# Attention probabilities turned by TensorE, with PSUM evictions on VectorE and ScalarE, in a fused layer on eight cores

**Profile.** How to read it: one execution, slowest core, us unless ns; L and a number is a source line. 1 busy time by engine, 2 the same in 40 slices (tenths; PEclk the granted TensorE clock), 3 DMA queues, 4 the chain that set the end, 5 groups by cost and what they waited for, 6 DMA issues and landing times.

```text
span 6145.4 us, 61028 instructions; the slowest of 8 cores (5944.4 to 6145.4 us)
## 1 busy us (share of the span) xinstructions
PE 4062.6 (66%) x20994; PEld 2311.7 (38%) x20994; DVE 2349.0 (38%) x3416; ACT 2120.8 (35%) x2389; POOL 1072.0 (17%) x699
## 2 busy tenths in 40 slices
PE   4799995321556666669969994333433443899998
PEld 2334442110334444434424441111211111677776
DVE  5455553210355566623328883222223222010111
ACT  4433321321455455536553342333333333000000
POOL 0001114988600000000001112222222222000000
PEclk8778886555676778779989997666766676999999
DMA  4266654999987779886758885234243323522221
GB/s 155 93 192 215 219 165 110 220 180 153 213 145 140 140 147 164 152 199 236 257 186 270 273 274 174 104 134 135 108 135 119 133 108 134 206 77 78 93 93 55
DMA packets 830944, 980.50 MB, mean 160 GB/s; under 512 B 661776, under 2 KB 711216, under 8 KB 777776
## 3 DMA queue, kind: packets, MB, share of 16 engines
q1 hardware_dynamic: 755136, 681.86, 43.3%
q0 software_dynamic: 75504, 294.72, 15.7%
HBM read 632.47 MB, written 201.36 MB: 136 GB/s over the span
## 4 chain that ended last, share of the span: by engine, by line
PE 41%; DMA 19%; issue 8%; SPq 7%; ACT 7%; DVE 6%; DVEq 5%; POOL 4%; ACTq 3%; POOLq 0%
PE pM L1343 14%; PE pPr L485 11%; SPq L589 5%; DMA at<-at_sc 4%; POOL ga L1281 4%; PE pO L1095 4%; DMA wch<-w2T 4%; PE pO L642 3%; PE pS L622 3%; DMA w2t_sc<-tern 3%; PE pV L393 2%; PE pF L910 2%; DVE sneg L690 2%; DVEq L1125 2%; DMA atT<-atok 2%
## 5 line engine op out<-in xcount | busy, mean ns | idle before, releaser
L1095 PE MATMUL pO<-wob,at 128*128 128x512 bf16 x2048 | 515.1, 416 | 882.7 <-DMA at<-at_sc 881.0
L642 PE MATMUL pO<-v_km,PT 128*128 128x129 bf16 x4352 | 461.8, 271 | 834.3 <-ACT atok L710 521.1
L910 PE MATMUL pF<-w1b,xq1b 128*128 128x512 fp8e4 x4096 | 910.9, 386 | 107.6 <-DVE abuf L941 62.1
L721 ACT ACTIVATE Pp<-sneg,nmx 128x128 bf16<-128x128 f32 (+15 forms) x512 | 615.4, 1203 | 879.8 <-DVE sneg L690 878.0
L1343 PE MATMUL pM<-w2r,x2q 128*128 128x512 fp8e4 x4096 | 886.8, 379 | 37.6 <-DMA w2r<-w2t_sc 37.5
L690 DVE TENSOR_SCALAR_CACHE_REDUCE sneg<-pS 128x1024 f32<-128x1024 f32 (+7 forms) x512 | 506.0, 990 | 892.5 <-PE pS L630 593.1
L1343 PEld LDWEIGHTS pM<-w2r,x2q 128*128 128x128 bf16 x4096 | 698.4, 171 | 225.8 <-issue 40.7
L642 PEld LDWEIGHTS pO<-v_km,PT 128*128 128x128 bf16 x4352 | 370.0, 123 | 949.3 <-issue 944.2
L485 PE MATMUL pPr<-xn_fm,wpr 128*128 128x512 bf16 x2560 | 673.8, 437 | 30.5 <-ACT wpr L466 30.5
L1095 PEld LDWEIGHTS pO<-wob,at 128*128 128x128 bf16 x2048 | 211.9, 105 | 1173.2 <-issue 982.4
L910 PEld LDWEIGHTS pF<-w1b,xq1b 128*128 128x128 bf16 x4096 | 405.4, 99 | 612.8 <-issue 175.1
(11 more groups left out here) (139 smaller groups left out, 4255.6 us busy)
## 6 DMA issues: line engine op xcount, KB each, us to landing
wch<-w2T SPq DMA_DIRECT2D x128, 1024.0 KB, 7.7
w1a<-w1T SPq DMA_DIRECT2D x128, 512.0 KB, 4.5
wch<-w1T POOLq DMA_DIRECT2D x64, 1024.0 KB, 10.6
h_sc<-abuf POOLq DMA_DIRECT2D x32, 2048.0 KB, 13.2
at<-at_sc SPq DMA_DIRECT2D x64, 1024.0 KB, 11.8
ga<-h_sc SPq DMA_DIRECT2D x32, 2048.0 KB, 7.8
wst<-wkq SPq DMA_DIRECT2D x80, 512.0 KB, 4.5
xq_sc<-x2st POOLq DMA_DIRECT2D x32, 1024.0 KB, 4.3
```

The costliest lines, as they stand in the source:

```text
L642: ins = t.matmul(pO2[p % 2][:, (i % 2) * 129: (i % 2) * 129 + 129], PT[i % NP][:, kt * 128:(kt + 1) * 128], v_km[:, vb:vb + 129], start=(k ...
L721: s.activation(Pp[i % NP][:, 0:n], sneg[i % 3][:, 0:n], AF.Exp, scale=-1.0, bias=nmx[:, col:col + 1]).then_inc(S("f_exp"), 1)
L910: ins = t.matmul(pF[u % 4][:, nb * 512:(nb + 1) * 512], xq1b[:, qt * D + dc * 128: qt * D + (dc + 1) * 128], w1b[bp % 2][:, dc * 1024 + nb ...
L1095: ins = t.matmul(pO[u % 4][:], at[u % 3][:, h * 128:(h + 1) * 128], wob[db % 2][:, h * 512:(h + 1) * 512], start=(h == 0), stop=(h == 31))
```

**Starting point.**

| | us |
|---|---|
| median of three runs | 6114.12 |
| lowest, highest | 6113.69, 6275.08 |
| profiled execution, its own time | 6146.91 |
| its span, slowest core | 6145.4 |
| PE busy in the span | 4062.6 (66%) |
| DVE busy | 2349.0 (38%) |
| ACT busy | 2120.8 (35%) |
| POOL busy | 1072.0 (17%) |
| attention matmuls L642, first to last start | 1024.3 to 2674.6 |

**Computes.**

```python
xn = layernorm(x)                       # per core: [2048, 2048]
# attention: 32 query heads, 8 key/value heads, head size 128
q, k = rope(q), rope(k)
scores = einsum('bhqd,bhkd->bhqk', q, repeat(k, 4)) / sqrt(128)
attn = softmax(where(causal, scores, min))
s = einsum('bhqk,bhkd->bhqd', attn, repeat(v, 4)) @ W_out.T
# feed-forward with ternary weights, 2048 -> 8192 -> 2048
h = layer_norm(gelu(silu(bitlinear158(xn, w1, b1))))
g = silu(bitlinear158(h, w2, b2))
y = x + s * g
```

**Change tried.** The probabilities of a row are turned by TensorE against an identity, 128x128 at a time, into one of two new bf16 PSUM tiles `pP`, three rows (`LT`) behind the scores. Each turned chunk is copied to `PT`: by ScalarE for the second chunk of a long row and for the short rows of odd number, by VectorE otherwise. The score tiles `pS` go from three to two, `Pp` from seven buffers to five, `PT` from seven to four, and `LAG` from six to five. In the order of TensorE the chunks of scores and of turns alternate, then comes the multiplication with the values. ScalarE scales an output pair ahead of an exponential, where it did so behind one. SyncE keeps the transposes of the outputs `atok`.

```diff
-NP, LAG = 7, 6
+NP, NPT, LT, LAG = 5, 4, 3, 5
...
-    pS = [pst(p3, f"pS{j}", [128, 1024], F32) for j in range(3)]
+    pS = [pst(p3, f"pS{j}", [128, 1024], F32) for j in range(2)]
+    pP = [pst(p3, f"pP{j}", [128, 1024], BF16) for j in range(2)]
...
+    def on_act(i, c):
+        return c == 1 if n_chunks(i) == 2 else i % 2 == 1
...
     def F_sync(s):
...
-        for i in range(NR):
-            qt = rows[i][0]
-            n = (qt + 1) * 128
-            s.wait_ge(S("f_exp"), i + 1)
-            if i >= NP:
-                s.wait_ge(S("f_av"), i - NP + 1)
-            s.dma_start_transpose(
-                out=PT[i % NP][:, 0:n].rearrange("p (k q) -> p k q", q=128),
-                in_=Pp[i % NP][:, 0:n]).then_inc(S(f"f_pt{i % NP}"), 16)
...
+        for g in range(NG + 1):
+            if g < NG:
+                at_turn(g)
+            if g >= 1:
+                at_store(g - 1)
+            if g % 8 == 6 and g // 8 + 2 < NT:
+                q_load(g // 8 + 2)
...
     def F_pe(t):
...
+        def turn(i, c):
+            tc = ch0[i] + c
+            t.wait_ge(S("f_exp"), i + 1)
+            if tc >= 2:
+                turn_evicted(t, tc - 2)
+            for j in range(width(i, c) // 128):
+                o = c * 1024 + j * 128
+                ins = t.transpose(pP[tc % 2][:, j * 128:(j + 1) * 128],
+                                  Pp[i % NP][:, o:o + 128], identb[:])
+            ins.then_inc(S("f_tr"), 1)
...
-        for i in range(NR):
-            scores(i)
-            if i == LAG:
-                t.wait_ge(S("f_wr"), 1)
-            if i >= LAG:
-                attend(i - LAG)
-        for i in range(NR - LAG, NR):
-            attend(i)
+        t.wait_ge(S("f_wr"), 1)
+        for i in range(NR + LAG):
+            j, b = i - LT, i - LAG
+            for c in range(2):
+                if i < NR and c < n_chunks(i):
+                    scores(i, c)
+                if 0 <= j < NR and c < n_chunks(j):
+                    turn(j, c)
+            if b >= 0:
+                attend(b)
...
     def F_vec(v):
...
+        for i in range(NR + LAG):
+            j, b = i - LT, i - LAG
+            if i < NR:
+                drop(i, 0)
+            if 0 <= j < NR:
+                turned(j)
+            if i < NR and n_chunks(i) == 2:
+                drop(i, 1)
+            if b >= 0 and b % 2 == 1:
+                recip(b // 2)
...
     def F_act(s):
+        def turned(i):
             for c in range(n_chunks(i)):
+                if not on_act(i, c):
+                    continue
+                tc, w = ch0[i] + c, width(i, c)
+                s.wait_ge(S("f_tr"), tc + 1)
+                if i >= NPT:
+                    s.wait_ge(S("f_av"), i - NPT + 1)
+                s.copy(PT[i % NPT][:, c * 1024:c * 1024 + w],
+                       pP[tc % 2][:, 0:w]).then_inc(S("f_ta"), 1)
...
+        for i in range(NR + LAG + 2):
+            j, b = i - LT, i - LAG - 2
+            if 0 <= j < NR:
+                turned(j)
+            if b >= 0 and b % 2 == 0:
+                evict(b // 2)
+            if i < NR:
+                expo(i)
```

More of the change, by code:

```diff
@@ L143, in build_nc @@
     Pp = [sb(p3, f"Pp{j}", [128, T], BF16) for j in range(NP)]
-    PT = [sb(p3, f"PT{j}", [128, T], BF16) for j in range(NP)]
+    PT = [sb(p3, f"PT{j}", [128, T], BF16) for j in range(NPT)]
     nmx = sb(p3, "nmx", [128, 8], F32)
@@ L555, in width, with turn_evicted @@
         return min(1024, (rows[i][0] + 1) * 128 - c * 1024)
+    def on_act(i, c):
+        return c == 1 if n_chunks(i) == 2 else i % 2 == 1
+    n_act = [0]
+    for i in range(NR):
+        for c in range(n_chunks(i)):
+            n_act.append(n_act[-1] + on_act(i, c))
+    chunk_of = [(i, c) for i in range(NR) for c in range(n_chunks(i))]
+    def turn_evicted(e, tc):
+        if on_act(*chunk_of[tc]):
+            e.wait_ge(S("f_ta"), n_act[tc + 1])
+        else:
+            e.wait_ge(S("f_td"), tc + 1 - n_act[tc + 1])
     def F_sync(s):
@@ L608, in F_pe, with scores @@
     def F_pe(t):
-        def scores(i):
+        def scores(i, c):
             qt, kvh, r = rows[i]
-            if i % 32 == 0:
+            if i % 32 == 0 and c == 0:
                 t.wait_ge(S(f"f_q{qt % 2}"), 16 * (qt // 2 + 1))
[L613 to L632, removed]
@@ new lines, in scores @@
+            ch, w = ch0[i] + c, width(i, c)
+            ps = pS[ch % 2]
+            if ch >= 2:
+                t.wait_ge(S("f_mx"), ch - 1)
+            last = c == n_chunks(i) - 1
+            for b0 in range(0, w, 512):
+                wb = min(512, w - b0)
+                diag = last and b0 + wb == w
+                ins = t.matmul(
+                    ps[:, b0:b0 + wb],
+                    qbuf[qt % 2][:, kvh * 512 + r * 128:
+                                 kvh * 512 + (r + 1) * 128],
+                    k_fm[:, kvh * T + c * 1024 + b0:
+                         kvh * T + c * 1024 + b0 + wb],
+                    start=True, stop=not diag)
@@ new lines, in scores @@
+            if last:
+                ins = t.matmul(ps[:, w - 128:w], identb[:], trib[:],
+                               start=False, stop=True)
+            ins.then_inc(S("f_s"), 1)
+        def turn(i, c):
[8 more added lines that the diff above has]
+            ins.then_inc(S("f_tr"), 1)
@@ L638, in attend @@
                 t.wait_ge(S("f_ev"), p - 1)
-            t.wait_ge(S(f"f_pt{i % NP}"), 16 * (i // NP + 1))
+            for c in range(n_chunks(i)):
+                turn_evicted(t, ch0[i] + c)
             for kt in range(qt + 1):
@@ L643, in attend @@
                                           (i % 2) * 129 + 129],
-                               PT[i % NP][:, kt * 128:(kt + 1) * 128],
+                               PT[i % NPT][:, kt * 128:(kt + 1) * 128],
                                v_km[:, vb:vb + 129],
@@ L650, in F_pe, with drop @@
                  stop=True).then_inc(S("f_wt"), 1)
-        for i in range(NR):
-            scores(i)
-            if i == LAG:
-                t.wait_ge(S("f_wr"), 1)
-            if i >= LAG:
-                attend(i - LAG)
-        for i in range(NR - LAG, NR):
-            attend(i)
+        t.wait_ge(S("f_wr"), 1)
[8 more added lines that the diff above has]
+                attend(b)
         barrier(t, 3)
     def F_vec(v):
+        def drop(i, c):
+            ch, w = ch0[i] + c, width(i, c)
+            col = 2 * (i % 4) + c
+            v.wait_ge(S("f_s"), ch + 1)
+            if c == 0 and i >= 3:
+                v.wait_ge(S("f_exp"), i - 2)
+            if c == 1:
+                v.drain()
+            v.tensor_scalar(sneg[i % 3][:, c * 1024:c * 1024 + w],
+                            pS[ch % 2][:, 0:w], -1.0,
+                            nmx[:, col - 1:col] if c == 1 else None,
+                            ALU.mult, ALU.min,
+                            accum_out=nmx[:, col:col + 1]
+                            ).then_inc(S("f_mx"), 1)
+        def turned(i):
+            for c in range(n_chunks(i)):
+                if on_act(i, c):
+                    continue
+                tc, w = ch0[i] + c, width(i, c)
+                v.wait_ge(S("f_tr"), tc + 1)
+                if i >= NPT:
+                    v.wait_ge(S("f_av"), i - NPT + 1)
+                v.tensor_copy(PT[i % NPT][:, c * 1024:c * 1024 + w],
+                              pP[tc % 2][:, 0:w]).then_inc(S("f_td"), 1)
         def recip(p):
@@ L713, in evict, with expo @@
             ins.then_inc(S("f_ev"), 1)
-        for i in range(NR):
+        def expo(i):
             n = (rows[i][0] + 1) * 128
@@ L719, in F_act @@
             if i >= NP:
-                s.wait_ge(S(f"f_pt{i % NP}"), 16 * (i // NP))
+                s.wait_ge(S("f_tr"), ch0[i - NP + 1])
             s.activation(Pp[i % NP][:, 0:n], sneg[i % 3][:, 0:n], AF.Exp,
```

**Estimate beforehand.** TensorE was taken as the first half's new floor, 1.55 us per row (1.9 with waits), saving 245 plus 40 us; late rows stayed at the old pace, +15. Total -270 of 6114: 5,845 us, range 5,710 to 5,990.

**Effect.** Change in run time: -9.5%.

The kernel became faster: the median of four runs is 5557.15 us (5506.39 to 5621.24), and the ratio to the time before is 0.905, with a 95% interval of 0.886 to 0.924. On 6114 us that is about 580 us less, and the prediction (5,845 us, range 5,710 to 5,990) expected less than half of it.

What follows compares the result with a forecast made beforehand.

Steps and rivals of the forecast that it cites:

- the wait for the transposed probabilities: First half of attention: TensorE waits for DMA-transposed probabilities, up to 26 us at a time, while rows take 4.1 us.
- the high DMA share: First half of attention: DMA share above 1.0, while PE, DVE and ACT are busy no more than 1.2 us per row.
- the loop: Late attention rows: TensorE waits for the attended output's eviction, through score, copy and exponential; a row takes 3.66 us.
- the floor for the long rows: Late rows: VectorE 3.5 us, TensorE 4.0 us per row, at the old pace; between -60 and +60 us, taken as +15.
- A 1024-wide eviction: Copying turned probabilities from PSUM: 1.03 us, measured on ScalarE, assumed the same for VectorE; 1.1 us per late row.
- the old granted clock of 0.77: Late rows: TensorE charged 2.4 + 1.6 = 4.0 us per row at 0.77, less if denser work is granted more.
- The added 460 us of TensorE work: Attention stage: 4,352 TensorE transposes at 0.106 us each, priced like an attention matmul of nearly that size.
- The size of the short half: First half of attention: 245 us saved on 108 rows, and another 40 us on the remaining short rows.
- some 108 rows in the middle: First-half attention rows at 4.1 us each: expected 1.9 us with waits, 205 us in place of 450, 245 saved.
- all the others: Short attention rows outside the 108: expected to give another 40 us.
- That sum: First-half TensorE floor per row: 1.17 + 3.5 x 0.106 = 1.55 us.

**Why the prediction was right in its direction and wrong in its size.**

The main cause has two parts, one for each half of the attention stage. The 256 short rows (up to 1,024 keys) went from 715 to 349 us because the DMA transposes left SyncE, whose issue of them had set the pace. The 256 long rows went from 859 to 697 us because ScalarE scales the outputs earlier in its order, so that TensorE no longer waits for it. The four corners of the two parts of the change, in us for short and long rows, where slack is the number of rows between ScalarE's exponential ahead of an output scaling and the product that waits for that scaling:

| | DMA transposes | TensorE transposes |
|---|---|---|
| slack of one row | 715, 859 (before) | 447, 911 (cores 4 to 7) |
| slack of three rows | 693, 680 | 349, 697 (after) |

**The short rows were won by taking the DMA transposes from SyncE.** The transposes alone are worth 268 us with the old slack and 344 us with the new one; the slack alone is worth 22 us with DMA transposes and 98 us with TensorE's. The prediction named the wait for the transposed probabilities and the high DMA share, which is right. What set the pace was SyncE's issue: the DMA instructions of four rows stand back to back there, 10.9 to 13.3 us for a group in the middle of the half, and 7.4 us with 61 of the 64 competing weight loads left out. On core 1 before, SyncE waited for exponentials 14.8 us in the 660 us of short rows, but 228.7 us in the 862 us of long ones. With few loads the half took 525 us, and 506 us with the output order changed as well. So some 190 us of the 715 were contention with the loads, and the rest of the gap to 349 us lay between SyncE's issue and whatever sets the new pace. The Trainium skill (Perfetto Trace Analysis, "What 'DMA-bound' means") counts a sequencer track solid with DMA slices as one of the places where a DMA-bound kernel is held, beside the DMA engines themselves. The trace agrees, with SyncE's groups of 7.4 us hardly a gap apart at a DMA share of 0.72. With the DMA transposes kept and the same transposes made on TensorE as well, for nobody, the short rows took 743 us, so a busier TensorE did not shorten them.

**The long rows were won by the order of ScalarE alone.** The prediction saw the loop (score, copy, exponential, output scaling, product) and that the change loosens it. With the DMA transposes kept and only the scaling placed earlier, the long rows fell from 859 to 680 us and the program by 4%. With TensorE's transposes and the old slack of one row they took 911 us. With two rows they took 698 us and with three 697: past two, more slack is worth nothing there. In the long rows the transposes on TensorE cost 17 us with the wide slack; they saved nothing.

**The step that failed** is the floor for the long rows. The prediction put VectorE at 3.5 us and TensorE at 4.0 us per row, late in the stage where the old pace was 3.66, and so took the old pace for the new floor: between 60 us less and 60 us more, where the runs have 162 us less. The same 41 rows took 3.00 us each after the change, with VectorE busy for 2.88 and TensorE for 2.66 us of it. Three terms were off.

- A 1024-wide eviction was charged to VectorE at ScalarE's 1.03 us. It took 0.685 us, as the row below shows. Over all long rows VectorE is busy 665.54/256 = 2.60 us per row, in a pace of 697/256 = 2.72.
- TensorE was charged at the old granted clock of 0.77, with a remark that a higher clock would lower the charge. It was granted 1.00 in the long rows and was busy 631.30/256 = 2.47 us per row. Before, it had waited for the output scaling 148 times in the long rows of core 3, 356.8 us in all, and now it did not.
- The added 460 us of TensorE work were 377, and the rest of the stage's matmuls shrank: the products from 461.8 to 347.5 us, the scores from 460.8 to 371.1.

The floor was also read in the longest rows only; over all long rows VectorE had been busy 529.12/256 = 2.07 us per row before, not 2.37, and the old pace was 859/256 = 3.36.

The group in stage F of the kernel after (busy us, mean ns, idle before):

```profile
L700 DVE COPY PT<-pP 128x1024 bf16<-128x1024 bf16 x272 | 186.4, 685 | 2.9 <-PE pP L642 2.9
```

The Trainium skill (VectorE: DVE Perf Modes, "The perf-mode tier table") caps a copy with a PSUM operand at twice the base rate, and at the base rate for fp32. The trace agrees: 0.685 us for this copy, against 1.21 us for VectorE's negated copy, another operation, of a tile of the same width in fp32 in the same stage.

**The size of the short half** was low too: 285 us saved were forecast, and the medians have 366. The forecast took 245 us for some 108 rows in the middle, from 450 to 205 us, and 40 us for all the others. On the core that it read, those rows went to 142 us (up to 169 on the other cores) and the others from 336 to 198 us, 138 saved in place of 40. The forecast put TensorE at 1.55 us per row at a clock of one half, and it was granted 0.86 in this half on the slowest core. That sum took 3.5 tiles of 128 keys per row, where the rows in question have 3 to 6, on average 4.5; this slip pulled the other way. That the time improved by more than the forecast is thus no credit to it: the loosened order was seen, and then written off against a floor that was not there.

**The clock was an effect, not the cause.** A granted clock of 1.00 is 2.4 GHz and 0.50 is 1.2 GHz; the values between are means over a stretch. Before the change core 3 was granted 0.74 in the long rows and took 868 us, and core 6 was granted 0.83 and took 855:

```profile
1796.00:2664.00 868.00, 551.91 (x4297) 375.34 (x4294) 529.12 (x1146) 476.38 (x509) 0.00 (x0) 0.74 0.82 149
1601.00:2456.00 855.00, 513.91 (x4225) 358.68 (x4300) 528.99 (x1151) 475.87 (x510) 0.00 (x0) 0.83 0.82 151
```

With the order changed and few weight loads, one core took 685 us at 0.74 and another 696 us at 0.89, so the higher clock was worth nothing there. With the order changed and transposes on TensorE that nobody read, the clock was 0.98, and the long rows took 700 us, against 680 at about 0.89 without them. And with TensorE's transposes and the old slack they took 911 us at 0.94. What the higher clock did was to let 4,352 transposes in at little cost.

**What the slowest core adds.** The metric is the slowest core. Before, the short rows took 661 to 799 us, depending on the core, and with few weight loads 520 to 527; after, 340 to 368. The longest stage of any core fell from 1656 to 1066 us. These 590 us are about what the program gained, and more than the 527 us between the medians.

**What bounds it now** is VectorE in the long rows. With all evictions on it they took 789 us, with VectorE busy for 758 of them, and 697 us with ScalarE taking every second chunk. In the short rows the same edit changed the half from 349 to 337 us, so there VectorE does not bind. What sets the 349 us was not isolated. A kernel that keeps DMA transposes in the long rows and turns only the short ones on TensorE was not tried; nor were the numbers of buffers and score tiles priced apart, except that two score tiles in place of three left the long rows at 700 us.

**What to carry to other kernels.**

In a software pipeline over several in-order engines, count in rows how far each buffer's release stands from its next use, at each place of each engine's order; a slack of one row cost 179 us of the long rows with DMA transposes and 214 us with TensorE's, and moving one call in ScalarE's order gave it back. When a change bundles a new mechanism with a new order, price the two apart before crediting the mechanism. Price an operation on the engine that will run it, at its own types, and where many small DMAs are in a loop, look at the issuing engine's own waits: SyncE's order looked equally full in the short and in the long rows before, and its 14.8 us of waits for exponentials in the one and 228.7 us in the other told which half it held back.

**What the hardware showed that was not expected.**

- A DMA transpose of a short row held SyncE for a median of 1.20 us with few weight loads (at most 3.7 us). Beside all the loads and stores the median was 1.25 us, but single ones took up to 18.3 us, and in the worst 300 us of one core the median was 2.4 us.
- The same DMA transposes landed after a median of 2.9 us with few loads, and 5.0 and 5.7 us, at most 39.6, with all of them.
- VectorE's copy of 1,024 bf16 columns from PSUM takes 0.685 us, ScalarE's 1.03 us.
- 4,352 more matrix instructions, 377 us as a group, raised TensorE's busy time in the attention stage by 78 us only (819 us on core 3 before, 897 us on core 1 after). The stage was granted 0.56 and 0.74 in its two halves before, and 0.86 and 1.00 after.
- With the order changed and few weight loads, the long rows took 685 us on a core that was granted 0.74 and 696 us on one that was granted 0.89.
